# The step from the last batch to the expert tiles: count order, filler products, and when the first lists are loaded

## The diff under test

In step 8, TensorE does the count before both halves of the shared expert's second block, where it stood between them. Two filler groups, whose results nobody reads, are added on TensorE: five products of 512 columns behind the turn of the last batch's rows in step 7, and eight behind the turns of the first two expert tiles. VectorE computes, once six batches are counted, whether expert 0 then has at least 512 rows (`count_full`): the result is the number of scatters that SyncE waits for on the second semaphore before it loads the first four lists, all of them, or all but the eighth batch's. The other four first lists wait for all. The last of the 16 rests is made behind the copy of the first tile's rows.

```diff
--- before.py
+++ after.py
@@ -988,6 +988,12 @@
         cls_early = turn[:, 1, :]
         slots_out = [sem(f"mix_slots_out{n}") for n in range(2)]
+        def keep_awake(pe, n):
+            for _ in range(n):
+                pe.matmul(made[:, 0, :], short(w_s_short[:, 0, 0, 0:P]), short(w_s_short[:, 0, 1, :]), start=True, stop=True)
+        mem["keep_awake"] = keep_awake
         experts = expert_programs(mem, dram, sem, turn, made, pairs)
         block = ctx.enter_context(nc.Block())
         cos, sin = mem["cos"][:, 1:T1], mem["sin"][:, 1:T1]
@@ -1045,10 +1051,12 @@
                     load_expert(b + 1)
                 if not this:
                     load_late()
-                    sp.wait_ge(mem["lists_made"], 1)
+                    sp.wait_ge(mem["lists_made"], 2)
                     tiles = [slot_tile(sp, mem, 0, r) for r in range(FIRST_X)]
-                    for n in range(2):
-                        sp.wait_ge(slots_out[n], 16 * (1 + TT * B))
+                    sp.wait_ge(slots_out[0], 16 * (1 + TT * B))
+                    sp.wait_ge(slots_out[1], sp.value_load(mem["full_i"][0:1, 0:1], min_val=16 * (1 + TT * (B - 2)),
+                                                           max_val=16 * (1 + TT * B)))
                     for r, q in enumerate(tiles):
                         load_slot(sp, mem, dram, q, r)
                 if prev and not this:
@@ -1058,6 +1066,7 @@
             sp.wait_ge(mem["unit_used"][NG - 1], B)
             load_expert(0)
             batches(sp, step)
+            sp.wait_ge(slots_out[1], 16 * (1 + TT * B))
             for r in range(FIRST_X, RING):
                 load_slot(sp, mem, dram, slot_tile(sp, mem, 0, r), r)
             experts[0](sp)
@@ -1301,11 +1310,10 @@
                 if prev:
                     if not this:
                         shared_up(b - 1, 0, (1,))
-                        shared_up(b - 1, 1, (0,))
                         count(b - 1, nxt)
                     if b == 1:
                         pe.wait_ge(ev["cls_done"], 1)
-                    shared_up(b - 1, 1, (0, 1) if this else (1,))
+                    shared_up(b - 1, 1)
                 if this and prev:
                     for m in range(2):
                         for c in range(DC):
@@ -1332,6 +1340,9 @@
                     if nxt:
                         pe.wait_ge(ev["hT_copied"], b + 2)
                     turn_rows(u2, "u2_turned")
+                    if not nxt:
+                        pe.wait_ge(ev["h2_done"], 2 * B)
+                        mem["keep_awake"](pe, 5)
                 if not prev:
                     class_down()
                 if nxt and prev:
@@ -1529,6 +1540,10 @@
                     class_act()
                 elif nxt:
                     place(b - 1, 1 - par)
+                if this and not nxt:
+                    dve.wait_ge(ev["counts_read"], b - 1)
+                    count_full(dve, cls_link, mem)
                 if this:
                     dve.wait_ge(ev["u2_turned"], b)
                     dve.wait_ge(ev["u2_stored"], 16 * b)
@@ -1542,8 +1557,7 @@
                             cut_weights(dve, mem, n)
                     shared_add(b - 1, 1 - par, 1)
                     if not this:
-                        for n in range(14, 2 * E):
-                            cut_weights(dve, mem, n)
+                        cut_weights(dve, mem, 2 * E - 2)
                 if this and not nxt:
                     cut_weights(dve, mem, 5)
                 if this:
@@ -1658,6 +1672,17 @@
             experts[4](dve, lambda: list_adds(dve, cls_link, mem, flat_backs))
+def count_full(dve, link, mem):
+    full = mem["ends"][:, 0:1]
+    link(dve.tensor_tensor(full, mem["next_slot"][:, 0:1], mem["slot0"][:, 0:1], ALU.subtract))
+    link(dve.tensor_scalar(full, full, float(FIRST_X * P), None, ALU.is_ge))
+    link(dve.tensor_scalar(full, full, -16.0 * 2 * TT, 16.0 * (1 + TT * B), ALU.mult, ALU.add))
+    dve.tensor_copy(mem["full_i"][:, :], full).then_inc(mem["lists_made"], 1)
 def count_tiles(dve, link, mem, scratch):
     counts, need, ends = (mem[n] for n in ("counts", "need", "ends"))
@@ -1755,7 +1780,7 @@
                     pool.wait_ge(y_added[1 - r % 2], 16 * (r // 2 + r % 2))
             else:
                 if isinstance(i, int) and (i, r) == (0, 3):
-                    pool.wait_ge(mem["lists_made"], 2)
+                    pool.wait_ge(mem["lists_made"], 3)
                 needed = pool.value_load(mem["tile_f"][0:1, 0, bass.ds(R * i + r, 1)].bitcast(I32), min_val=16, max_val=16 * (TILES // 2))
                 pool.wait_ge(y_added[1 - r % 2], needed)
             pool.wait_ge(ev["y_done"], R * i + r + 1)
@@ -1825,10 +1850,11 @@
         for e in range(3):
             pe.wait_ge(mem["expert_in"][e], 16 * 3)
         pe.wait_ge(mem["experts_in"], 16 * 3 * (E - 3))
-        pe.wait_ge(mem["lists_made"], 1)
+        pe.wait_ge(mem["lists_made"], 2)
         first = expert(pe, 0)
         for t in range(2):
             turn_x(0, t)
+        mem["keep_awake"](pe, 8)
         pe.wait_ge(mem["ev_cut"]["rest_made"], 2 * E)
         pe.wait_ge(mem["acc_done"], 2 * B)
         for which in range(2):
@@ -1869,7 +1895,7 @@
                 act.wait_ge(mem["down_done"], 2 * B)
             elif isinstance(i, int) and i == 0 and r == 1:
                 act.wait_ge(mem["acc_stored"], 16 * B)
-                act.wait_ge(mem["lists_made"], 2)
+                act.wait_ge(mem["lists_made"], 3)
             else:
                 act.wait_ge(ev["down_made"], R * i + r - 1)
             act.activation(short(wd[:, r % 2, 0, :, :]), mem["wd_e"][:, bass.ds(e, 1), :, :].rearrange("p e m n -> p (e m) n"),
@@ -1888,7 +1914,7 @@
                 if more:
                     shorten_down(i + (r + 1) // R, (r + 1) % R)
-        act.wait_ge(mem["lists_made"], 1)
+        act.wait_ge(mem["lists_made"], 2)
         act.wait_ge(mem["experts_in"], 16 * 3 * (E - 3))
         shorten_down(0, 0)
         silu(0, 0)
@@ -1950,6 +1976,7 @@
                 weigh(i, r)
         copy_x(0, 0)
+        cut_weights(dve, mem, 2 * E - 1)
         copy_x(1, 1)
         cut_down(0, 0)
         act(0, 0)
@@ -2055,7 +2082,7 @@
         with ExitStack() as alias:
             alias.enter_context(nc.sbuf_tensor("down_place", [P, E - 2, FC, D], FP32))
             mem["w_s_rest"] = alias.enter_context(nc.sbuf_tensor("w_s_rest", [P, 2, DC, F], FP32))
-        for name, shape, dtype in (("wd_e", [P, E, FC, D], FP32), ("tile_i", [P, 2, TILES], I32),
+        for name, shape, dtype in (("wd_e", [P, E, FC, D], FP32), ("tile_i", [P, 2, TILES], I32), ("full_i", [P, 1], I32),
                                    ("slot", [P, RING, 2], I32), ("x_in", [P, FIRST_X, D], FP32)):
             mem[name] = sb("k_" + name, shape, dtype)
```

## The computation

```python
def _L0_tok_ref(x, w_qkv, b_qkv, w_out, b_out):          # attention, 16 heads of 16
    qkv = jnp.einsum('bysd,ed->byse', x, w_qkv) + b_qkv
    ...
    attn = jax.nn.softmax(logits, axis=-1)
    vals = jnp.einsum('bhqk,bhkd->bhqd', attn, v)
    ...
    return jnp.einsum('bse,oe->bso', vals, w_out) + b_out

def _L0_attn_ref(u, a_params, B_w, C_w, D):              # a linear recurrence over the tokens
    ...
    y = jnp.einsum('sbn,dn->bsd', hs, C_w) + D * u
    return y

def _L0_ffn_ref(x, Wg_s, Wu_s, Wd_s, Wg, Wu, Wd, Wr, rb):
    def _expert(x, Wg, Wu, Wd):
        return jax.nn.silu(x @ Wg.T) * (x @ Wu.T) @ Wd.T
    shared = _expert(x, Wg_s, Wu_s, Wd_s)
    logits = jnp.einsum('bsh,eh->bse', x, Wr) + rb
    probs = jax.nn.sigmoid(logits)
    scores, idx = jax.lax.top_k(probs, TOP_K)            # TOP_K = 2 of 8 experts
    cw = (jax.nn.one_hot(idx, E_ROUTED, dtype=x.dtype) * scores[..., None]).sum(-2)
    out = shared
    for e in range(E_ROUTED):
        out = out + cw[..., e:e + 1] * _expert(x, Wg[e], Wu[e], Wd[e])
    return out

h = _L0_tok_ref(x, L0_tok_w_qkv, L0_tok_b_qkv, L0_tok_w_out, L0_tok_b_out)
h = jnp.concatenate([jnp.broadcast_to(cls_tok, (h.shape[0], 1, h.shape[2])), h], axis=1)
h = h + _L0_attn_ref(_layernorm(h, axis=-1), L0_attn_a_params, L0_attn_B_w, L0_attn_C_w, L0_attn_D)
h = h + _L0_ffn_ref(_layernorm(h, axis=-1), L0_ffn_Wg_s, ...)
```

## Where the time went without the edit

| what | value |
| --- | --- |
| median of 3 runs | 1169.42 us (1168.76 to 1169.72) |
| profiled execution, its own time | 1169.99 us |
| its span in the profile | 1168.3 us |
| PE busy over the span | 95% |
| DVE, ACT, POOL busy | 78%, 50%, 34% |
| PE, idle before L1788 for its gathered rows | 6.3 us |
| PE busy, 794 to 798 us | 0 of 4 us |
| granted clock, 798 to 806 us | 0.50 |
| granted clock, 810 to 820 us | 1.00, PE busy 10.00 of 10 us |
| last product of the kernel ends | 1158.5 us |

### One profiled run, no edit

The page is one execution under the profiler, slowest core; times in us unless marked ns, Lnnn a source line. Parts: engine busy times, 40 slices in busy tenths (PEclk is TensorE's granted clock), DMA queues, the critical chain, the costliest instruction groups (busy, mean ns, idle before and its releaser), DMA issues.

```text
span 1168.3 us, 22138 instructions
## 1 busy us (share of the span) xinstructions
PE 1112.9 (95%) x6022; PEld 713.9 (61%) x6023; DVE 916.5 (78%) x1567; ACT 584.5 (50%) x973; POOL 401.2 (34%) x516
## 2 busy tenths in 40 slices
PE   6998999999999999989999999977999999999996
PEld 3654333333333333477777777766888888888885
DVE  3788888888888888678888888786777777777775
ACT  3544777777777777641332322532444444444442
POOL 3011630101011111203455343453555555545553
PEclk9998999999999999999999999988999999999998
DMA  8786232323323332041345431222333333333332
GB/s 290 262 259 220 67 110 70 107 72 103 94 82 97 95 83 70 19 142 39 91 109 109 92 81 52 48 57 63 58 50 53 52 55 54 54 54 54 54 55 33
DMA packets 108691, 105.38 MB, mean 90 GB/s; under 512 B 42464, under 2 KB 97904, under 8 KB 108624
## 3 DMA queue, kind: packets, MB, share of 16 engines
q1 hardware_dynamic: 90528, 81.18, 24.3%
q0 software_dynamic: 18112, 23.57, 11.6%
HBM read 64.88 MB, written 39.68 MB: 89 GB/s over the span
## 4 chain that ended last, share of the span: by engine, by line
PE 70%; DVE 10%; POOL 5%; issue 4%; DMA 1%; ACT 1%; POOLq 0%; DVEq 0%; SPq 0%; ACTq 0%
PE mix_pairs L73 20%; PE pv L673 11%; PE by_key L662 10%; PE by_query L653 9%; PE mix_made L1821 9%; POOL kept_table L1103 4%; PE mix_turn L1808 3%; PE mix_made L1255 2%; PE mix_made L1243 2%; PE by_query L694 2%; PE mix_turn L1788 1%; DVE mix_stats L1433 1%; DVE k_mix_u L1443 1%; DVE mix_h L1429 1%; DVE mix_back L1486 1%
## 5 line engine op out<-in xcount | busy, mean ns | idle before, releaser
L747 DVE TENSOR_REDUCE k_neg_max<-by_query 128x2 f32<-128x1024 f32 x240 | 282.8, 1220 | 49.0 <-PE by_query L653 46.2
L807 ACT ACTIVATE k_wu_e<-by_key 128x512 f32<-128x512 f32 x512 | 270.2, 600 | 65.5 <-PE by_key L662 65.4
L662 PE MATMUL by_key<-k_wg_e 99*128 99x512 bf16 x512 | 175.2, 384 | 3.4 <-DVE pv L783 3.0
L1765 POOL DMA_INDIRECT out_rows<-x_y,k_slot x72 | 114.0, 1583 | 158.3 <-PE mix_turn L1788 111.6
L653 PE MATMUL by_query<-k_wg_e 96*128 96x512 bf16 x480 | 144.7, 382 | 0.0
L1863 ACT ACTIVATE x_gate<-mix_pairs 128x512 f32<-128x512 f32 x72 | 43.0, 597 | 200.8 <-PE mix_pairs L73 200.8
L673 PE MATMUL pv<-k_wu_e,k_wd_e 128*17 128x512 f32 x1024 | 134.6, 598 | 0.2 <-ACT k_wu_e L807 0.2
L73 PE MATMUL mix_pairs<-w_short,x_T 128*128 x288 | 121.7, 423 | 2.1 <-issue 2.1
L1821 PEld LDWEIGHTS mix_made<-x_wd,x_acts_T 128*128 128x128 f32 x864 | 111.2, 188 | 7.4 <-ACT x_acts_T L1886 0.9
L73 PE MATMUL mix_pairs<-w_short,x_rest 128*128 x288 | 114.6, 398 | 0.0
L1821 PE MATMUL mix_made<-x_wd,x_acts_T 128*128 128x256 f32 x864 | 112.6, 279 | 0.7 <-ACT x_acts_T L1886 0.7
(11 more groups left out here) (244 smaller groups left out, 1950.3 us busy)
## 6 DMA issues: line engine op xcount, KB each, us to landing
k_wg_e<-kept_qk SPq DMA_DIRECT2D x384, 64.0 KB, 2.1
kept_qk<-k_qk_parts SPq DMA_DIRECT2D x32, 384.0 KB, 3.1
kept_v<-k_v_ones SPq DMA_DIRECT2D x8, 544.0 KB, 5.1
k_wd_e<-kept_v SPq DMA_DIRECT2D x32, 136.0 KB, 2.7
k_wu_e<-in_xT POOLq DMA_DIRECT2D x8, 512.0 KB, 5.9
kept_heads<-k_wd_e SPq DMA_DIRECT2D x8, 512.0 KB, 3.0
k_heads_in<-kept_heads SPq DMA_DIRECT2D x8, 512.0 KB, 10.2
k_wg_e<-in_wg_e SPq DMA_DIRECT2D x8, 512.0 KB, 7.6
```

Source lines behind the costliest of these rows:

```text
L662: pe.matmul(by_key[:, key_bank(job), :], k_rows[0:SROWS, g, h, kt * P:(kt + 1) * P], q_rows[0:SROWS, g, h, :], start=True, stop=True).then ...
L747: dve.tensor_reduce(neg_max[:, g % 2, 2 * n:2 * n + 2], by_query[:, bank:bank + 2, :], AX.X, ALU.max, negate=True).then_inc(query_read, 1)
L807: act.activation(probs[:, key_tile(j) // 2 * G + j // 2 % G, j % 2, :], by_key[:, key_bank(job), :], ACT.Exp, scale=float(HD) ** -0.5).the ...
L1765: pool.indirect_dma_start(out=dram["out"], in_=y[:, r % 2, :], in_offset=None, compute_op=ALU.add, out_offset=bass.IndirectOffsetOnAxis(ap ...
```

## Forecast, written ahead of the run

It took the 35 us between the last batch's router and the expert tiles as the bound: first product 4.5 us earlier plus 1.7 us of clock, minus 0.2, gave 6.0 us, so 1163.4 us, range 1160.5 to 1167.0.

## On the chip

The kernel needs nearly the same time, 0.26% less.

| what | before | after |
| --- | --- | --- |
| median of 14 runs, us | 1168.97 (1166.62 to 1170.41) | 1165.55 (1164.71 to 1167.49) |
| ratio, 95% interval | | 0.9974 (0.9966 to 0.9983) |
| profiled execution, its own time | 1169.99 | 1165.81 |
| its span | 1168.3 | 1164.1 |
| count starts (first product with the triangle) | 773.7 | 770.4 |

The change gives 3.4 us by the medians, 3.0 us by the ratio, and 4.2 us by the two profiled executions. From the end of the first 18 products to the last product both traces take 349.9 to 350.0 us, so all that the traces differ by arises between the router of the last batch and that point.

What follows compares the result with a forecast made beforehand.

Steps and rivals of the forecast that it cites:

- The count follows the choice at once: Last batch's count on TensorE: with the first filler holding the clock, about 2.9 us earlier; otherwise about 1.5 us.
- The test on chip holds: Expert 0 has some 770 rows after six batches, so list loads finish under the scatters instead of awaiting the last.
- VectorE has the rests ready for the first copy at 793.2: VectorE's cuts before the expert tiles, less one moved behind the first copy, end at 793.2 instead of 797.2.
- The gathered rows are there at 791 to 793: GpSimd's first gather follows its last scatter, so its data land at about 791 to 793, against 799.9.
- First product at 797.8, against 802.3: Copy, second turn and eight fillers at low clock (8 x 0.42) bring the first expert product 4.5 us earlier.
- 1.7 us of clock come back: First 18 expert products: fillers take over the slow products; 18 took 6.22 us, full clock makes 4.2.
- The slower way, 1171.3 us: Test fails, gather still lands near 799.5, eight fillers delay the first product 3.4 us less some 1.5; slower: chance 0.04.

## Afterwards

### Why the prediction was right, and where it was 2 us off

The prediction was 1163.4 us with a range of 1160.5 to 1167.0; the kernel took 1165.55 us against 1168.97 before. Some words first. The count is the few products by which TensorE numbers the rows of the last batch. From it VectorE makes the tile lists, GpSimd writes the row numbers to a table in HBM by scatters (indirect DMAs), SyncE loads the list of each expert tile from the table (the list loads), and GpSimd gathers the tile's rows. The fillers are the added products whose results nobody reads.

The main cause of the gain is that the first expert product starts 2.6 us earlier (799.4 instead of 802.0 us from the start of the trace), by two moves; its first eighteen products then take 1.6 us less. First, the last batch's count leaves TensorE 3.3 us earlier (770.4 instead of 773.7): with all scatters awaited and no eight fillers, but with the five fillers ahead of it and the later last rest, it gives 1.6 us (ratio 0.9986, 0.9977 to 0.9995). Second, the first four list loads no longer wait for the last scatter, which lands nearly 5 us after its start. On top of the count this gives 3.6 us with the eight fillers (1.0005, 0.9996 to 1.0014, against 0.9974, 0.9966 to 0.9983), and 2.3 us without them, where the intervals just overlap and the two kernels ran on different chips. In the one trace of the kernel with all scatters awaited and the fillers the clock fell and the count came 0.9 us late; whether its other executions share that is not shown. The eight fillers take back about 0.9 us with the early lists (0.9974 with, 0.9966 without; these intervals overlap too) and 2.2 us without them. So 1.6 + 2.3 - 0.9 is the 3.0 us measured, which is one way through these four kernels; the other way is 1.6 - 2.2 + 3.6. What each part is worth depends on which others are there.

Point by point:

- **The count follows the choice at once, 2.9 us earlier, if the clock holds.** Right. VectorE's wait for it fell from 3.29 to 0.37 us and the granted clock rose from 0.50 to 1.00. Without the five fillers the clock was 0.50 again, VectorE got the count 1.7 us later, and the kernel took 1166.85 us; with the count in its old place as well it took 1168.64 us. The fillers make the high clock likelier and don't secure it: of five traces that have them, four show 1.00 and one 0.69, and the three without show 0.50, 0.50 and 0.69. In the kernel with all scatters awaited and the eight fillers in, these eight took 3.41 us at a granted clock of 0.50, so one started every 0.426 us. The Trainium skill (TensorE: Matmul & The Clock Gate, Part 1) says that back-to-back products of 512 columns follow each other every 426.7 ns at the lower clock; that trace agrees.
- **The test on chip holds, so the lists load under the scatters.** Right. The first list load was issued at 785.7, where the last scatter had only just started (785.6).
- **VectorE has the rests ready for the first copy at 793.2.** Missed in this trace, it was 794.7. VectorE waited 2.08 us for the shared expert's down products where it had waited 0.41, since these took 8.85 us instead of 7.17, with a granted clock of 0.68 from 782 to 786. The forecast had kept the timing of the kernel before there.
- **The gathered rows are there at 791 to 793.** This is the step that failed: the first tile's rows could be turned at 794.5 and the second tile's at 796.2, and it is the second that the fillers and the first product stand behind. Three terms were missing. SyncE reads four list numbers and one count of scatters into registers one after another between the tile lists (782.1) and the first load (785.7), 3.6 us; the reads of the list numbers had been covered by the wait for the scatters. In all five traces with the early list loads these 3.6 us are the same. The list load then lands 4.02 us after its issue and not 1.69, behind 1 MB of late weights: with the lists issued ahead of the weights it took 2.18 us. And the second gather starts only at 793.0, 2.3 us behind the first. The Trainium skill (DMA: Bandwidth & Descriptors, section Queues, rings and completion order) says that each transfer engine takes descriptors of a queue in ring order and that a completion count lands only after every earlier write of that engine; the two runs agree, 4.02 us behind the weights and 2.18 ahead of them.
- **First product at 797.8, against 802.3.** Read in the same way, from the chain of waits, it came at 799.6, 2.7 us earlier than before where 4.5 were forecast. The eight fillers took 3.0 us where 3.4 were priced, but began at 796.6 and not at 794.4.
- **1.7 us of clock come back.** Right, with 1.6: the eighteen products took 4.65 us instead of 6.22. What wasn't weighed is that the fillers cost more in waiting than that: without them the products started 3.0 us earlier (0.4 of it an execution that was ahead from the start), ran 1.1 us longer, and the kernel took 1164.72 us.
- **The slower way, 1171.3 us, if the lists wait for the last scatter.** Its mechanism is real and its size was too large. With that wait put back the kernel took 1169.54 us, no gain at all; the first product started at 803.0, later than in the kernel before. The forecast left the gather's landing near 799.5; but the scatters follow the earlier count, and the gather landed at 797.4.

In the traces the gain is 4.2 us, 1.8 short of the forecast 6.0, and this is the start of the first product, 2.7 us earlier instead of 4.5. The late rows are enough to make it: in the trace without the eight fillers the down products took 7.17 us, VectorE stood free from 792.5, and the second tile's rows still came only at 795.8. But in the changed kernel's own trace VectorE was almost as late. It had waited 0.3 us when the first rows came, and rows on time would have let the fillers start only about 0.5 us sooner (an estimate: 0.3 us at the first copy, and 0.2 us between the point where the second turn could have started and its start). So with that clock the two delays overlap, and mending one of them alone gives back little.

The medians give 3.4 us, 0.8 less than the traces: the profiled execution of the kernel before, from whose rows the sum was made, was 1.0 us above its median, and that of the changed kernel 0.3. The clock ahead of the old count isn't the same in every execution: another trace with the same TensorE instructions there shows 0.69 where the kernel before shows 0.50, with the count at 773.6 and 773.7.

Two neighbouring changes gave nothing. The early lists with the eight fillers but the count in its old place, and no five fillers, took 1168.64 us (0.9996, 0.9987 to 1.0005), since the tile lists that the loads wait for hang on the same count. And the lists issued ahead of the weights took 1169.25 us: the list load became 1.8 us shorter, and the gather behind it took 8.08 us beside the weights and the store of the last output rows. No run moves the last rest alone; in the changed kernel's trace that move is worth about 0.6 us, an estimate from its rows, as the first copy would else start at 795.8 instead of 794.9.

### What to carry to other kernels

When a wait is removed, price what it had covered: register loads on the issuing engine, a queue already full of large loads, the second of two serial gathers. A filler product can pay where TensorE has nothing else to do and the next products are on the critical path; in front of work that is nearly ready, eight at half clock cost more waiting than the clock gave back, clearly so with all scatters awaited (2.2 us) and by 0.9 us, within the intervals, with the early lists. Small loads that release the next step should neither stand behind large ones nor push the large ones under the gather that follows; here the one order cost the list load 1.8 us, the other cost the gather over 4.

### What the runs showed of the hardware

- The same 1 KB list load landed after 1.69 us with idle transfer engines, 2.18 us ahead of two 512 KB loads and 4.02 us behind them (3.98 to 4.72 in the four traces with that order). An indirect gather of 128 rows took 3.1 to 3.9 us, and 8.08 us beside the same two loads and a 512 KB store, though it is on another queue.
- SyncE needed 3.6 us from the tile lists to its first list load, for five values read from SBUF into registers.
- The granted clock fell to 0.69 in one of five traces in the same stretch of the same instructions, where the other four kept 1.00; and in the changed kernel's trace it was 0.68 from 782 to 786, which made the shared expert's down products 8.85 us instead of 7.17, as the seven other traces have them, all behind the same wait of 2.2 us. VectorE was still free 0.3 us before the rows from the gather came, so it cost nothing in this trace.
